# A four-layer block whose pair loop is written out, with some waits moved and new step orders

**Trace summary.** The page is one execution under the profiler, slowest core; times in us unless marked ns, Lnnn a source line. Parts: engine busy times, 40 slices in busy tenths (PEclk is TensorE's granted clock), DMA queues, the critical chain, the costliest instruction groups (busy, mean ns, idle before and its releaser), DMA issues. The chain is left out here.

```text
span 1591.8 us, 22294 instructions
## 1 busy us (share of the span) xinstructions
PE 1102.4 (69%) x8419; PEld 661.8 (42%) x8419; DVE 869.7 (55%) x1576; ACT 723.4 (45%) x1010; POOL 221.6 (14%) x316
## 2 busy tenths in 40 slices
PE   3667677577857687587775777667785768758574
PEld 2333444254524554244442554335452445424333
DVE  6272467545684347743676445853468434683453
ACT  2515463454626455363634536254462644526212
POOL 0020014001130013100240011300113001130030
PEclk9557878687868778596786868778596785958776
DMA  4000000000000000000000000000000000000000
GB/s 162 4 15 1 1 4 9 8 8 2 4 9 8 8 4 9 8 3 6 4 9 8 8 2 4 9 8 8 1 4 9 8 8 1 1 1 1 8 0 7
DMA packets 16905, 15.26 MB, mean 10 GB/s; under 512 B 6067, under 2 KB 15763, under 8 KB 16534
## 3 DMA queue, kind: packets, MB, share of 16 engines
q1 hardware_dynamic: 16790, 13.69, 2.8%
HBM read 11.59 MB, written 2.10 MB: 9 GB/s over the span
## 5 line engine op out<-in xcount | busy, mean ns | idle before, releaser
L1183 DVE TENSOR_REDUCE NM<-PB 128x4 f32<-128x1024 f32 (+1 forms) x224 | 258.6, 1218 | 43.0 <-PE PB L479 32.9
L792 ACT ACTIVATE PROB<-PB 128x1024 f32<-128x1024 f32 x224 | 217.4, 1024 | 52.6 <-PE PB L547 37.7
L538 PE MATMUL PB<-KT,QT 25*128 25x256 f16 x512 | 67.4, 367 | 97.9 <-DVE NM L1183 96.7
L771 ACT ACTIVATE QT<-PB 128x1024 f16<-128x1024 f16 x48 | 46.5, 1022 | 192.3 <-PE PB L366 192.3
L1089 POOL TENSOR_TENSOR RSTD<-VE,NHALF 128x2 f32<-128x2 f32 x16 | 12.0, 750 | 749.3 <-DVE VE L1412 749.3
L1109 POOL TENSOR_TENSOR A<-A,RR 128x512 f32<-128x512 f32 x64 | 84.0, 1326 | 200.9 <-DVE A L1478 200.9
L366 PE MATMUL PB<-IDH,QN 128*128 128x128 f16 x768 | 78.2, 272 | 44.6 <-DVE QN L1202 39.1
L1478 DVE TENSOR_TENSOR_SCAN A<-WS,A 128x512 f32<-128x512 f32 x64 | 90.8, 1419 | 2.2
L366 PEld LDWEIGHTS PB<-IDH,QN 128*128 128x128 f16 x768 | 65.0, 125 | 58.6 <-DVE QN L1202 44.5
L1213 DVE COPY OTT<-PB 128x1024 f32<-128x1024 f32 x16 | 19.6, 1225 | 127.5 <-PE PB L555 108.2
L555 PE MATMUL PB<-PROB,V 128*32 128x256 f32 x1024 | 82.0, 446 | 10.3 <-DVE EX L1337 9.9
(11 more groups left out here) (229 smaller groups left out, 2221.5 us busy)
## 6 DMA issues: line engine op xcount, KB each, us to landing
W<-in_wall SPq DMA_DIRECT2D x1, 2272.0 KB, 10.1
X<-in_x SPq DMA_DIRECT2D x8, 256.0 KB, 4.0
C<-in_ctx_in SPq DMA_DIRECT2D x8, 256.0 KB, 2.7
out_x<-OUT SPq DMA_DIRECT2D x8, 256.0 KB, 2.2
M<-in_mask SPq DMA_DIRECT2D x8, 128.0 KB, 2.1
W<-in_wall SPq DMA_DIRECT2D x1, 1024.0 KB, 7.4
W<-in_wall SPq DMA_DIRECT2D x1, 640.0 KB, 7.0
MXR<-in_mask SPq DMA_DIRECT2D x8, 64.0 KB, 3.7
```

Of the source, the lines that this page charges most:

```text
L538: last = mm(PB[:, bank + b, D * k:D * k + D], QT[rows_, c, 4 * a + tt, :], KT[rows_, c, tt:8:4, :], start=True, stop=True)
L771: return act.activation(o, a, ACT.Copy, scale=scale)
L792: act.activation(PROB[:, slot:slot + 2, :], PB[:, bank:bank + 2, :], ACT.Exp).then_inc(sem["exp_done"], 1)
L1183: dve.tensor_reduce(dst, PB[:, bank:bank + 2, :].rearrange("p b (h s) -> p b h s", s=width), X_AXIS, ALU.max, negate=True).then_inc(sem["m ...
```

**Starting point.**

| quantity | before |
|---|---|
| median of 3 runs | 1580.18 us (1575.67 to 1585.61) |
| the profiled execution's own time | 1593.71 us |
| its span in the profile | 1591.8 us |
| mean granted TensorE clock | 0.745 of full speed |
| PE busy | 1102.4 us (69%) |
| PEld busy | 661.8 us (42%) |
| DVE busy | 869.7 us (55%) |
| ACT busy | 723.4 us (45%) |
| POOL busy | 221.6 us (14%) |
| instruction queue 8 / 14 | 1.26 MB / 0.31 MB |

**Task.**

```python
def reference(x, ctx, ...):            # x, ctx: 16 sequences of 128 tokens x 256
    # layer 0: attention, 32 heads of 8 over 8 key heads, out projection, residual, layer norm
    x = L0(x, ctx)
    # layer 1: channels 128 x time 256 view, 32 head-halves, softmax mean and std of v, instance norm
    x = L1(x, ctx)                     # (xn * std + mean) * mask
    # layer 2: attention, 16 heads of 16, layer-normed keys, gated residual
    x = L2(x, ctx)
    # layer 3: token shift, five mixes, a recurrence over time, group norm, feed-forward
    xn = ln(x); sx = token_shift(xn)
    x5 = xn + sx * (maa_stack + tanh((xn + sx * maa_x) @ maa_w1) @ maa_w2)
    w, r, k, v, g = projections of x5
    def step(s, rkvw):                 # per head: an 8 x 8 state
        a = k_t[:, :, :, None] * v_t[:, :, None, :]
        out = einsum('bhk,bhkd->bhd', r_t, u * a + s)
        return a + w_t[..., None] * s, out
    x = x + (group_norm(scan(step)) * g) @ Wo.T
    xn2 = ln(x); sx2 = token_shift(xn2)
    return x + sigmoid(xr @ Wr.T) * (square(relu(xk @ Wk.T)) @ Wv.T)
```

**Modification.** The loop of each engine becomes a Python loop, so that the seven rounds (and SyncE's six) are written out one after the other and every wait value is a constant. The waits of TensorE and ScalarE for the end of layer 3, which stood in the last layer-3 step, are put in the second step of the next layer 3; ScalarE's small idle activation there is dropped, and `act3` counts two instead of three. TensorE's wait for `att3_read` moves two steps later, to just before its next use. Two waits of VectorE for its own results are dropped or moved behind a step's end. All four strings of `ORDER` are new.

```diff
@@ -72,7 +72,7 @@
     x_in=16, c_in=16, m0_in=16, mx_in=16, s0_in=32, out_stored=16,
     max_scores=28, max_read=28, exp_scores=28, exp_done=28, pv_done=28,
     m_split=5, nm=3, m_t=3, m_sb=6, mask_t=1, mask_sb=1, opened=1, mask_set=16, mx_step=3, st_cols=1,
-    dve3=18, act3=3, x3_free=1,
+    dve3=18, act3=2, x3_free=1,
     xh3=2, xh3_t=2, xnt3=4, xm3=1, xxx3=1, xxt3=2, mix3=5, t53=5, x53=5, wd3=1, ew3=1, ws3=1,
     proj3=7, k3_sb=1, v3_sb=1, r3_sb=1, g3_sb=1, vt3_sb=1, gt3=1,
     vd3=8, a3=8, sc3=8, pr3=8, ruk3=1, att3=2, att3_sb=1, att3_read=1, d83=1, sq3=1, var3=3, rstd3=3,
@@ -84,10 +84,10 @@
 
 
 ORDER = {
-    "pe": "LALALLALALALLALLALAAALAAAALAAAAALALALALAALAAAALLAAALALALAALAAAAAAAAALAA",
-    "act": "ALLALLALALALLLAALALALAAAALALAAAAAALAALLAAALAALAAAALALLALAAAALLAAAAAAAAA",
-    "pool": "LLALLALALALLLAAAAAALLAAAALAAALLAAAALAAAALAALALALALAAALALAAALLAAAALAAAAA",
-    "dve": "LALALLALALAALLALALAALALLAAALAAAAAALLLAAAAALALAAALALLAAALAAALAAALAAAAAAA",
+    "pe": "ALLALLALALALLALLALAAALAALAAAALALLAAAAAAAAALLAALAALALALALAALAAAAAAAAAAAL",
+    "act": "ALLALLALALALLLAAALAAAAAAALLLLALAAAAALLAAAAAAALLAAALALALLALAALAAAAAAAAAA",
+    "pool": "ALLLAALALLALAAALALLALLALLAALLAAAAALAAAALALALAALAALAAAAAAAAALLAAAAAAAAAL",
+    "dve": "LALLALALALALALAALAALLALLLAAAAAAALAALAAAALAALLAAALAAALLAAALLAAAAAAAAAALA",
 }
 
 
@@ -259,7 +259,7 @@
             for _ in attention(0, True):
                 pass
             eng.wait_ge(w3_in, 16 * N_WEIGHTS3)
-            with eng.Fori(1, NPAIR) as j:
+            for j in range(1, NPAIR):
                 a, b = attention(j, False), layer3(j - 1, False)
                 for step in order:
                     next(a if step == "A" else b)
@@ -325,7 +325,7 @@
                 sp.dma_start(ov[j - 1], OUT[:, :, :]).then_inc(sem["out_stored"], 16)
 
             load(1, 0)
-            with sp.Fori(2, NPAIR) as j:
+            for j in range(2, NPAIR):
                 load(j, j - 1)
                 state_and_store(j - 1)
             state_and_store(NPAIR - 1)
@@ -656,6 +656,9 @@
                     last.then_inc(sem["mix3"], 1)
 
                 yield
+                if j > 0:
+                    pe.wait_ge(sem["tr3"], at(j - 1, "tr3"))
+                    pe.wait_ge(sem["l3_done"], at(j - 1, "l3_done"))
                 pe.wait_ge(sem["xh3"], at(j, "xh3", 1))
                 turn_pair(6, lambda b, c: XH3[:, b, P * c:P * c + P]).then_inc(sem["xh3_t"], 1)
                 yield
@@ -736,9 +739,9 @@
                         last = mm(PB[:, 6 + b, D * c + 16:D * c + 32], RUK[:, c, b, :], GSEL[:, 0:16], start=True, stop=True)
                 last.then_inc(sem["att3"], 1)
                 yield
+                yield
+                yield
                 pe.wait_ge(sem["att3_read"], at(j, "att3_read"))
-                yield
-                yield
                 pe.wait_ge(sem["y3"], at(j, "y3"))
                 turn_pair(6, lambda b, c: Y[:, D * b + P * c:D * b + P * c + P]).then_inc(sem["y3_t"], 1)
                 yield
@@ -757,9 +760,6 @@
                 pe.wait_ge(sem["kk3"], at(j, "kk3"))
                 to_tokens(7, "fv3", KK).then_inc(sem["ff2"], 1)
                 yield
-
-                pe.wait_ge(sem["tr3"], at(j, "tr3"))
-                pe.wait_ge(sem["l3_done"], at(j, "l3_done"))
                 yield
 
             turns(pe, ORDER["pe"], attention, layer3)
@@ -960,6 +960,8 @@
                                        bias=vec(b, c), scale=vec(w, c)).then_inc(sem["xnt3"], 1)
 
                 yield
+                if j > 0:
+                    act.wait_ge(sem["l3_done"], at(j - 1, "l3_done"))
                 affine(1, "ln1w", "ln1b")
                 yield
                 act.wait_ge(sem["xxx3"], at(j, "xxx3"))
@@ -1022,9 +1024,6 @@
                 act.activation(TR[:, :], PB[:, 6, :], ACT.Tanh, scale=0.5).then_inc(sem["tr3"], 1)
                 yield
                 yield
-                act.wait_ge(sem["l3_done"], at(j, "l3_done"))
-                act.activation(IDLE[:, 0:1], TG[:, :], ACT.Copy).then_inc(sem["act3"], 1)
-                act.wait_ge(sem["act3"], at(j, "act3", 3))
                 yield
 
             turns(act, ORDER["act"], attention, layer3)
@@ -1275,7 +1274,7 @@
                 dve.tensor_reduce(SM[:, :, 2], MXF[:, :, :], X_AXIS, ALU.add).then_inc(sem["mx_step"], 1)
                 dve.wait_ge(sem["mx_step"], own("mx_step"))
                 dve.reciprocal(SM[:, :, 2], SM[:, :, 2]).then_inc(sem["mx_step"], 1)
-                dve.wait_ge(sem["mx_step"], own("mx_step"))
+                own("mx_step")
                 yield
                 for m in range(8):
                     if m == 4:
@@ -1504,8 +1503,9 @@
                 dve.wait_ge(sem["dve3"], own("dve3"))
                 dve.wait_ge(sem["d83"], at(j, "d83"))
                 tt(ATT[:, :], DD[:, :], GT[:, :], ALU.mult).then_inc(sem["dve3"], 1)
-                dve.wait_ge(sem["dve3"], own("dve3"))
-                yield
+                scaled = own("dve3")
+                yield
+                dve.wait_ge(sem["dve3"], scaled)
                 dve.wait_ge(sem["sq3"], at(j, "sq3"))
                 dve.tensor_reduce(G8[:, 1, :], h3(SQ[:, :]), X_AXIS, ALU.add).then_inc(sem["var3"], 1)
                 yield
```

More of the change, by code:

```diff
@@ L738, in layer3 @@
                 yield
-                pe.wait_ge(sem["att3_read"], at(j, "att3_read"))
                 yield
                 yield
+                pe.wait_ge(sem["att3_read"], at(j, "att3_read"))
                 pe.wait_ge(sem["y3"], at(j, "y3"))
```

**Forecast.** The prediction took chains running from engine to engine, not any one engine, to bound the loop. Its terms gave 1580.2 - 15.4 (jumps) - 6 (orders), about 1559 us, 8 times in 10 between 1530 and 1581 us.

**After the run.** New time over old: 0.963, so faster.

The changed kernel takes 1519.28 us (median, 1518.06 to 1523.45); the kernel before took 1578.9 us beside it (1575.67 to 1585.61). The ratio is 0.963, 95% interval 0.959 to 0.968: 59.6 us less.

What follows compares the result with a forecast made beforehand.

Steps and rivals of the forecast that it cites:

- The step on the jump: At the loop's six jumps back, idle time with nothing else running lies on the path; written-out code saves 15.4 us.
- The term of 15.4 us: Idle time before line 1404 at six jumps back of the seven-round loop, predicted to be saved by written-out code.
- The step on the orders: VectorE's later gate step and GpSimd's earlier last products save 6 us over seven rounds, a twelfth of 76.4 us standing.
- The step that called the moved waits worth little: Waits for layer 3's end were met some 20 us before the round's end, so moving them gains little.
- The feared stall: TensorE's channel sums, after 16 attention steps not 19, wait 4.8 us a round: 33 us, 1598 us; slower chance 0.09.
- The sum: Whole kernel: 1580.2 us less 15.4 us for jumps and 6 us for orders, about 1559 us.

**Why the prediction was wrong.**

The prediction said faster, 1559 us, and named two terms: 15.4 us for the jumps back of the loop and 6 us for the new orders. The direction was right, but the gain is 59.6 us and not 21: the measured 1519 us is below its range, which ended at 1530 us.

The main cause of the measured outcome is that only the written-out loop and the new orders together give rounds in which TensorE's granted clock stays high, on top of some 5.7 us less in each round. All seven rounds take 177.4 to 177.5 us at a mean granted clock of 0.80; in the traced execution of before the rounds grew from 183 to 191 us while the clock fell from 0.78 to 0.74. The four combinations were run, with the mean granted clock over each kernel's runs beside the time. The kernel before took 1583.3 us (0.746 to 0.764); with the loops written out alone it took 1584.6 us (0.732 to 0.744), no gain; with the new orders alone, in the loop, 1566.8 us (0.751 to 0.765); with both, and the other moved waits left as they were, 1518.5 us (0.783 to 0.785).

The step on the jump said that nothing else runs during it, so that its stand lies on the path and is saved when the loop is written out. It was right about the stand and failed at what follows. The stand of 2.6 us is gone in the written-out kernel, and its first round is 2 us shorter; but in all later rounds the clock drops to 1.2 GHz about 3 us into the round and stays there for some 37 us, and each takes 187.7 us. The term of 15.4 us was given back whole. That the clock makes these rounds long was tested by giving TensorE five more products per round at the round's start, results thrown away: the clock stayed at 2.4 GHz there, rounds took 180 to 184 us, and the time fell from 1.003 to 0.972 of that of the kernel before (1584.6 and 1552.8 us, on two chips), with the old orders, though the products themselves delayed layer 3's start by 1.7 us. Whether the filled stand or that delay kept the clock was not separated.

The step on the orders mis-sized its term. The first round takes 180.0 us with the new orders in the loop and 183.1 us without, 3 us a round or some 21 us over seven, not 6. This is not at a like clock (0.80 and 0.78), so some of it is clock too. The prediction looked for the gain in VectorE's wait at the gate step, which did not change (76.4 us, then 78.6 us). The traces put it elsewhere, in two places. Four of GpSimd's products no longer run beside VectorE's norm, whose operations fall from about 1.3 us to about 0.45 us; they run beside the scans instead, three of which rise from 1.22 to 1.81 us, so that 1.3 us are left of the 2.6 us. And TensorE has its channel sums to do where it had stood 3.67 us for that norm; its next transposes take 0.62 us at 2.4 GHz and not 1.03 us at 1.2 GHz. How much each of the two gives was not tested apart. The Trainium skill, page "SBUF — State Buffer", section "SBUF: two separate sides", says that VectorE's operations with two SBUF inputs and GpSimd's that read SBUF share a port pair which one holds for a whole instruction; the lengths of the norm and of the scans agree. VectorE's own earlier step is not the cause: put back, the kernel took 1519.2 us.

The step that called the moved waits worth little held: 1518.5 us without them. The feared stall, TensorE waiting ahead of its earlier channel sums, did not come.

The sum was missing a term for the clock. 6 jumps of 2.6 us and seven rounds of 3 us make 37 us, and the rest of the 59.6 us, some 23 us, is left to the clock that holds from round to round; this is a remainder and was not measured by itself. In the written-out kernel that same term went the other way and cancelled the first. The profile had hinted at it: TensorE's mean clock was 0.745, and the slices ranged from 0.5 to 0.9. The Trainium skill, page "TensorE: Matmul & The Clock Gate", section "HAM oscillation — how this bites in real kernels", tells of a kernel whose TensorE stood in every turn of its loop and so met the lower of two clock levels in every turn. The written-out kernel agrees, with 1.2 GHz for some 37 us near the start of each round from the second on; the changed kernel, which stands as long at that place, does not.

What stays open is why the clock falls at a round's start in one kernel and not in another. Just after the round's start, ahead of layer 3's first transposes, TensorE stands 2.57 us in the changed kernel and 2.48 us in the written-out one, and both were about as busy just before. So the stand alone does not decide.

**What to carry to other kernels.**

Where a loop's rounds are bound by chains and TensorE runs at both clock levels, compare round lengths with the granted clock per round before adding up savings: a saved stand can be given back whole, and two savings together can pay more than their sum. Judge changes to such a kernel together as well as apart, since they need not add. If a round has one length at first and another from the second round on, look at the clock in windows of a few microseconds and find the stretch where it differs.

**What the hardware showed that was not expected.**

- Rounds settle on fixed lengths: 187.7 us six times over in the written-out kernel, 177.5 us six times over in the changed one, though their first rounds were only 3.7 us apart (181.1 us at 0.78 and 177.4 us at 0.80).
- Products without use made one kernel faster: the kernel with only its loops written out went from 1.003 to 0.972 of the time of the kernel before. In the changed kernel the same products left the ratio as it was (0.964, and 0.963 without them), with five of seven rounds some 3 us longer than without.
- At a jump back of the hardware loop VectorE and TensorE stood about 2.5 us each (15.4 us of VectorE in six jumps); written out, these stands were gone.
- Moving GpSimd's products did not free VectorE of them: its norm operations beside them had taken about 1.3 us and not 0.45 us, and the scans then took 1.81 us and not 1.22 us.
